# A two-layer graph attention kernel: layer 0 with keys on partitions, from inputs transposed on the host

## The edit

The host also passes x and adj transposed, and the weight matrices other than the folded pair transposed. Layer 0 is computed with keys on partitions: xT comes from DMA, w = M xT takes the place of g, s0 is already the transposed score tile, the exponential's bias is per key, and the mask is the transposed adj. So the transposes of x and of the masked exponentials on TensorE are gone, and the hi and lo parts are made from SBUF tiles. The row sums are now a column of a0: v0_hi has a column of ones and one of zeros, a0 is 258 columns wide and uses one PSUM bank per row block, and its reciprocals are taken just before h0. xT_hi and xT_lo are double buffered, w shares a PSUM bank with the second half of a0 and waits for h0, and v1 no longer waits for p0T_lo. The orders on all engines are rewritten.

```diff
 TENSOR_ORDER = """
-transpose:0
-scores:0 v1
-scores:1 transpose:1 g
-scores:2 x1T transpose:2 attend_last r
-scores:3 q
-scores:4 transpose:3 s0
-scores:5 k transpose:4 v0 transpose:5
-scores:6 y p0T
-scores:7 transpose:6 transpose:7 xT attend_first a0
+scores:0 transpose:0
+scores:1 transpose:1 w v1
+scores:2 x1T
+scores:3 transpose:2 attend_last r transpose:3 q s0
+scores:4 k transpose:4
+scores:5 transpose:5 v0
+scores:6 y
+scores:7 transpose:6 attend_first transpose:7 a0
 """
 SCALAR_ORDER = """
-copy:0
-exp:0 g copy:1 x1T
+copy:0 copy:1 copy:2
+exp:0 w x1T
 exp:1
-exp:2 q copy:2 r copy:3
-exp:3 oT p0 k copy:4 v0
-exp:4 copy:5
-exp:5 p0T xT copy:6
+exp:2 r copy:3 q oT p0
+exp:3 k p0T copy:4 v0
+exp:4 copy:5 xT
+exp:5 copy:6
 exp:6 copy:7
 exp:7
 """
 VECTOR_ORDER = """
 copy:0
 mask:0 stats0 rsum
-mask:1 norm0 v1 g x1T
-mask:2 rows copy:1
-mask:3 q oT copy:2 copy:3
-mask:4 p0m copy:4 k
-mask:5 copy:5 v0 copy:6
-mask:6 h1 p0T stats1
-mask:7 copy:7 xT h0
+mask:1 norm0 copy:1 v1 w
+mask:2 x1T copy:2
+mask:3 copy:3 rows oT q
+mask:4 copy:4 p0m
+mask:5 k copy:5
+mask:6 v0 h1 copy:6 p0T
+mask:7 xT stats1 h0 copy:7
 """
 GPSIMD_ORDER = """
 neg:0 rstd0
-neg:1 x1_plus rsum_wide x_plus
+neg:1 rsum_wide
 neg:2
-neg:3
-neg:4 oT_lo
-neg:5
+neg:3 x1_plus oT_lo
+neg:4
+neg:5 x_plus
 neg:6
 neg:7 rstd1 norm1
 """
 
...
 SETUP = ("m0", "biases", "wv0", "wq1", "wk1", "wv1", "wo1", "out_bias")
 SPLIT = tuple(name for name in SETUP if name not in ("biases", "out_bias"))
+BY_TENSOR = ("m0", "biases", "out_bias")
...
-    -1: "g setup:wk1 x1T setup:wv1 setup:wo1 q s0 k v0 setup:out_bias p0T xT a0",
+    -3: "setup:m0 setup:biases",
+    -2: "w s0 v0 a0",
+    -1: "w x1T q s0 k v0 setup:out_bias a0",
 }
 SCALAR_FILL = {
-    -3: "xT setup:m0",
-    -2: "g setup:wv0 p0 v0 p0T setup:wq1 xT",
-    -1: "g setup:wk1 x1T setup:wv1 q setup:wo1 p0 k v0 p0T xT",
+    -3: "xT setup:m0 setup:wv0",
+    -2: "w p0 xT v0 p0T setup:wq1 setup:wk1",
+    -1: "w setup:wv1 setup:wo1 x1T q p0 k v0 p0T xT",
 }
 VECTOR_FILL = {
-    -3: "xT setup:m0 setup:biases",
-    -2: "g setup:wv0 rows p0m v0 p0T setup:wq1 xT h0",
-    -1: "stats0 norm0 g setup:wk1 x1T rows setup:wv1 q setup:wo1 p0m k v0 p0T setup:out_bias xT h0",
+    -3: "xT setup:m0 setup:biases setup:wv0",
+    -2: "w rows p0m xT v0 p0T setup:wq1 setup:wk1 h0",
+    -1: "stats0 norm0 w x1T setup:wv1 setup:wo1 rows q p0m k v0 p0T xT setup:out_bias h0",
 }
+GPSIMD_FILL = {
+    -2: "x_plus",
+    -1: "rstd0 x_plus",
+}
...
-        xT_hi, xT_lo = sb("xT_hi", [C, N], F32R), sb("xT_lo", [C, N], F32R)
-        g_hi, g_lo = sb("g_hi", [C, N], F32R), sb("g_lo", [C, N], F32R)
-        v0_hi, v0_lo = sb("v0_hi", [C, D], F32R), sb("v0_lo", [C, D], F32R)
+        xT_hi, xT_lo = ([sb(f"{n}{i}", [C, N], F32R) for i in range(2)] for n in ("xT_hi", "xT_lo"))
+        w0_hi, w0_lo = sb("w0_hi", [C, N], F32R), sb("w0_lo", [C, N], F32R)
+        v0_hi, v0_lo = sb("v0_hi", [C, D + 2], F32R), sb("v0_lo", [C, D + 2], F32R)
...
-        sum0, rsum0 = sb("sum0", [C]), sb("rsum0", [C])
+        rsum0 = sb("rsum0", [C])
...
-        v1_ps, r_ps, k_ps, p0T_ps = [work[0]] * 4
-        g_ps, q_ps, v0_ps, xT_ps = [work[1]] * 4
-        x1T_ps, s0_ps, y_ps, a0_ps = [work[2]] * 4
-
-
-        x_landed, adjf_landed, adjh_landed = ([sem(f"{n}{i}") for i in range(2)] for n in ("x_landed", "adjf_landed", "adjh_landed"))
+        v1_ps, r_ps, k_ps = [work[0]] * 3
...
                 if t.peeled and t.offset == -1:
                     load_layer1()
                 if nxt.valid:
+                    if t.peeled and t.offset == -3:
+                        load_layer0()
                     if (nxt + (-2)).started:
-                        sp.wait_ge(xT_full, (nxt + (-2)).count())
-                        sp.nop(nofuse=True)
+                        sp.wait_ge(xT_hi_done, (nxt + (-2)).count())
+                        sp.wait_ge(xT_lo_done, (nxt + (-2)).count())
+                    sp.nop(nofuse=True)
+                    load_xT(nxt)
+                    if (nxt + (-2)).started:
+                        sp.wait_ge(p0m_done, (nxt + (-2)).count())
+                    sp.nop(nofuse=True)
+                    load_adj(nxt, adjT, adj_front, adjf_landed)
+                    if (nxt + (-2)).started:
                         sp.wait_ge(row_dot_done, (nxt + (-2)).count(C))
                         sp.wait_ge(x_plus_done, (nxt + (-2)).count())
                     sp.nop(nofuse=True)
                     load_x(nxt)
-                    if t.peeled and t.offset == -3:
-                        load_layer0()
-                    if (nxt + (-2)).started:
-                        sp.wait_ge(p0m_done, (nxt + (-2)).count(C))
-                    sp.nop(nofuse=True)
-                    load_adj(nxt, adj_front, adjf_landed)
                 if mid.valid:
                     if (mid + (-2)).started:
...
+            nc.gpsimd.memset(f32(v0_hi[:, :, D:D + 1]), 1.0).then_inc(consts_made, 1)
+            nc.gpsimd.memset(f32(v0_hi[:, :, D + 1:]), 0.0).then_inc(consts_made, 1)
+            nc.gpsimd.memset(f32(v0_lo[:, :, D:]), 0.0).then_inc(consts_made, 1)
...
-                    if front.started:
-                        pe.wait_ge(v0_lo_done, front.count())
-                    transposes(xT_ps, x_sb[coming.parity]).then_inc(xT_full, 1)
-
-                def front_g():
+                def front_w():
                     wait_setup(pe, front, "m0")
+                    pe.wait_ge(xT_hi_done, front.count())
                     pe.wait_ge(xT_lo_done, front.count())
-                    for a in range(C):
-                        mm = three_passes(g_ps[:, a, :], (w_hi["m0"], w_lo["m0"]), (xT_hi, xT_lo), slice(a * P, (a + 1) * P))
-                    mm.then_inc(g_full, 1)
+                    if mid.started:
+                        pe.wait_ge(h0_done, mid.count(C))
+                    for a in range(C):
+                        mm = three_passes(w_ps[:, a, :], (w_hi["m0"], w_lo["m0"]), (xT_hi[front.parity], xT_lo[front.parity]),
+                                          slice(a * P, (a + 1) * P))
+                    mm.then_inc(w_full, 1)
...
+                    pe.wait_ge(w_lo_done, front.count(C))
                     if mid.started:
                         pe.wait_ge(q_lo_done, mid.count(C))
                     for a in range(C):
...
 
                 def heads_v1():
                     wait_setup(pe, t, "wv1")
-                    pe.wait_ge(p0T_lo_done, mid.count())
+                    if tail.started:
+                        pe.wait_ge(k_lo_done, t.count(C))
                     for a in range(C):
                         mm = three_passes(v1_ps[:, a, :], (x1T_hi, x1T_lo), (w_hi["wv1"], w_lo["wv1"]), slice(a * P, (a + 1) * P))
                     mm.then_inc(v1_full, 1)
-
-                def front_p0T():
-                    if mid.started:
-                        pe.wait_ge(k_lo_done, mid.count(C))
-                    transposes(p0T_ps, p0m, lambda c: pe.wait_ge(p0m_done, front.count(C, c + 1))).then_inc(p0T_full, 1)
...
                     for c in range(C):
-                        mm = three_passes(a0_ps[:, c, :], (p0T_hi, p0T_lo), (v0_hi, v0_lo), slice(c * P, (c + 1) * P))
+                        mm = three_passes(a0_ps[c][:, 0:D + 2], (p0T_hi, p0T_lo), (v0_hi, v0_lo), slice(c * P, (c + 1) * P), slice(0, D + 2))
                     mm.then_inc(a0_full, 1)
...
-                act.wait_ge(setup_ps_full, SETUP.index(name) + 1)
+                if name == "m0":
+                    act.wait_ge(setup_ps_full, 1)
+                elif name == "wv0":
+                    act.wait_ge(value_landed, 16 * 2)
+                else:
+                    act.wait_ge(layer1_landed, 16 * LAYER1_LOADS)
                 for a in range(C):
-                    last = nc.scalar.copy(by_parts(name, w_hi[name][:, a, :]), by_heads(name, setup_ps[name][:, a, :]))
+                    last = nc.scalar.copy(by_parts(name, w_hi[name][:, a, :]), by_heads(name, setup_src[name][:, a, :]))
...
-                    act.wait_ge(xT_full, coming.count())
-                    nc.scalar.copy(xT_hi[:], xT_ps[:]).then_inc(xT_hi_done, 1)
-
-                def front_g():
+                    act.wait_ge(xT_landed[coming.parity], coming.count_of_parity())
+                    if mid.started:
+                        act.wait_ge(s0_full, mid.count())
+                        act.wait_ge(v0_full, mid.count())
+                    nc.scalar.copy(xT_hi[coming.parity][:], xT_sb[coming.parity][:]).then_inc(xT_hi_done, 1)
...
                     act.wait_ge(row_bias_done, front.count())
                     act.wait_ge(s0_full, front.count())
+                    if mid.started:
+                        act.wait_ge(p0m_done, mid.count())
                     for c in range(C):
                         nc.scalar.activation(p0[:, c, :], s0_ps[:, c, :], ACT.Exp, bias=row_bias[:, c:c + 1]).then_inc(p0_done, 1)
 
                 def front_p0T():
```

(113 more changed lines are left out.)

61 lines of the change are left out of this document (27 added, 34 removed).

## The computation

```python
# x: (32, 256, 256), adj: (32, 256, 256), float32
def _L0_gnn_ref(x, adj, Wq_w, Wq_b, Wk_w, Wk_b, Wv_w, Wv_b):
    query = jnp.einsum('bnd,od->bno', x, Wq_w) + Wq_b
    keyt = jnp.einsum('bnd,od->bno', x, Wk_w) + Wk_b
    value = jnp.einsum('bnd,od->bno', x, Wv_w) + Wv_b
    weight = jnp.einsum('bqd,bkd->bqk', query, keyt)
    weight = adj * jnp.exp(weight)
    weight = weight / jnp.sum(weight, axis=2, keepdims=True)
    return jnp.einsum('bqk,bkd->bqd', weight, value)

def _L1_gnn_ref(x, adj_matrix, bond_matrix, Wq, bq, Wk, bk, Wv, bv, Wo, bo, seq_len):
    # y = x W^T + b for q, k, v, cut into 8 heads of 32
    scores = jnp.einsum('bhqd,bhkd->bhqk', q, k) * SCALE
    scores = scores * (adj_matrix + bond_matrix)[:, None, :, :]
    attn = jax.nn.softmax(scores, axis=-1)
    ctx = jnp.einsum('bhqk,bhkd->bhqd', attn, v)
    return jnp.einsum('bse,fe->bsf', ctx, Wo) + bo

x = _layernorm(x + _L0_gnn_ref(x, adj, ...))
x = _layernorm(x + _L1_gnn_ref(x, adj, adj, ..., 256))
```

## The kernel as it stood

| what | before |
|---|---|
| median of three runs | 751.3 us |
| span of the profiled execution | 753.6 us |
| TensorE matmul (PE) busy | 703.3 us, 93% |
| TensorE weight load (PEld) busy | 635.2 us, 84% |
| VectorE (DVE) busy | 645.7 us, 86% |
| ScalarE (ACT) busy | 563.9 us, 75% |
| GpSimd (POOL) busy | 318.5 us, 42% |
| DMA, share of its engines | 53.7% on the main queue, 102.28 MB |
| chain that ended last, by engine | PE 42%, DVE 17%, ACT 13%, issue 13%, POOL 11% |

### Profiler output for the unedited kernel

How to read it: one execution, slowest core, us unless ns; L and a number is a source line. 1 busy time by engine, 2 the same in 40 slices (tenths; PEclk the granted TensorE clock), 3 DMA queues, 4 the chain that set the end, 5 groups by cost and what they waited for, 6 DMA issues and landing times.

```text
span 753.6 us, 22516 instructions
## 1 busy us (share of the span) xinstructions
PE 703.3 (93%) x6192; PEld 635.2 (84%) x6192; DVE 645.7 (86%) x2289; ACT 563.9 (75%) x1677; POOL 318.5 (42%) x711
## 2 busy tenths in 40 slices
PE   6789999999999999999999999999999999999783
PEld 6778898888889988888898888889888888988661
DVE  1788989999998999999899999989999999999761
ACT  2457888777778887777878777788878778788672
POOL 1123533454454345545434454543445454344433
PEclk9999999999999999999999999999999999999997
DMA  5166555546665454666555456655545665554440
GB/s 167 43 155 155 130 136 142 138 130 162 167 156 127 129 138 130 155 167 163 129 126 138 130 149 167 167 127 132 138 130 141 167 167 131 133 139 100 122 117 29
DMA packets 79445, 103.06 MB, mean 137 GB/s; under 512 B 11840, under 2 KB 46656, under 8 KB 79424
## 3 DMA queue, kind: packets, MB, share of 16 engines
q1 hardware_dynamic: 78608, 102.28, 53.7%
q10 hardware_dynamic: 816, 0.53, 0.2%
HBM read 27.27 MB, written 8.39 MB: 47 GB/s over the span
## 4 chain that ended last, share of the span: by engine, by line
PE 42%; DVE 17%; ACT 13%; issue 13%; POOL 11%; DMA 1%; SPq 1%; POOLq 1%; DVEq 1%; ACTq 0%
PE work L491 20%; PE pT_ps L500 7%; ACT probs L725 5%; POOL rstd L411 5%; PE oT_ps L570 4%; DVE masked L853 4%; DVE x L974 4%; PE work L500 4%; PE score_ps L587 3%; POOL out L423 3%; PE work L646 3%; ACT pT L732 2%; ACT parts L769 1%; ACT p L779 1%; DVE p0T_lo L834 1%
## 5 line engine op out<-in xcount | busy, mean ns | idle before, releaser
L725 ACT ACTIVATE probs<-masked,neg_max 128x256 f32<-128x256 f32 x512 | 257.2, 509 | 81.8 <-POOL neg_max L431 61.6
L431 POOL TENSOR_SCALAR neg_max<-row_max 128x2 f32<-128x2 f32 x256 | 56.1, 219 | 369.5 <-DVE row_max L853 362.2
L853 DVE CUSTOM_DVE_ANT_0 masked<-score_ps,adj_heads 128x256 f32<-128x256 f32 x512 | 195.2, 419 | 10.1 <-PE score_ps L587 6.1
L500 PE MATMUL pT_ps<-ident,probs 128*128 128x128 f32 x1024 | 149.6, 273 | 1.8 <-ACT probs L725 1.0
L500 PEld LDWEIGHTS pT_ps<-ident,probs 128*128 128x128 f32 x1024 | 116.8, 140 | 4.9 <-issue 1.2
L587 PE MATMUL score_ps<-stacks 128*128 128x256 f32 x512 | 113.6, 304 | 2.8 <-DMA stacks<-parts 2.7
L732 ACT COPY pT<-pT_ps 128x512 f32<-128x512 f32 x192 | 114.2, 595 | 2.6 <-PE pT_ps L500 2.5
L725 ACT ACTIVATION_READ_ACCUMULATOR probs<-masked,neg_max 128x1 f32 x512 | 100.0, 195 | 0.0
L587 PEld LDWEIGHTS score_ps<-stacks 128*128 128x128 f32 x512 | 78.4, 191 | 3.7 <-DMA stacks<-parts 2.5
L500 PE MATMUL work<-ident,x 128*128 128x128 f32 x256 | 47.6, 289 | 27.4 <-DVE x L974 22.0
L570 PE MATMUL oT_ps<-pT,v 128*32 128x256 f32 x1024 | 69.2, 388 | 0.7 <-ACT pT L732 0.7
(11 more groups left out here) (130 smaller groups left out, 2215.1 us busy)
## 6 DMA issues: line engine op xcount, KB each, us to landing
stacks<-parts SPq DMA_DIRECT2D x512, 128.0 KB, 2.3
x<-in_x SPq DMA_DIRECT2D x32, 256.0 KB, 2.8
adj_front<-in_adj SPq DMA_DIRECT2D x32, 256.0 KB, 3.0
adj_heads<-in_adj SPq DMA_DIRECT2D x32, 256.0 KB, 3.4
out_x<-out SPq DMA_DIRECT2D x32, 256.0 KB, 2.3
wk_sb<-in_L_gnn_Wk_w ACTq DMA_DIRECT2D x1, 256.0 KB, 4.0
wq_sb<-in_L_gnn_Wq_w SPq DMA_DIRECT2D x1, 256.0 KB, 4.3
wv_sb<-in_L_gnn_Wv_w ACTq DMA_DIRECT2D x1, 256.0 KB, 5.1
```

The costliest lines, as they stand in the source:

```text
L431: nc.gpsimd.tensor_scalar(neg_max[:, h, :], row_max[:, h, :], -SCALE, 0.0, ALU.mult, ALU.add).then_inc(neg_max_done, 1)
L500: mm = nc.tensor.transpose(dst[:, a, c * P:(c + 1) * P], src[:, c, a * P:(a + 1) * P], ident[:])
L725: nc.scalar.activation(probs[h % RING][:, c, :], masked[h % RING][:, c, :], ACT.Exp, bias=neg_max[:, h, c:c + 1], scale=SCALE, accum_out=r ...
L853: nc.vector.tensor_tensor_reduce(masked[h % RING][:, c, :], score_ps[h % 2][:, c, :], adj_heads[g.parity][:, c, :], 1.0, LOWEST, ALU.mult, ...
```

## Timing with the edit

New time over old: 0.973, so faster.

The changed kernel takes 731.2 us (median of four runs, 729.4 to 734.3) against 751.4 us for the kernel before (four runs, 751.1 to 752.4): a ratio of 0.973, 95% interval 0.970 to 0.977, 20 us less. The forecast was 726 us with a range of 714 to 740.

The account below looks back on a forecast made before the run. The prediction took TensorE to bound the kernel where the change acts: 751.3 - 28 (removed transposes) + 6 (charge on the loop over h0) - 3 (weight transposes, shorter start) = 726 us, 80% range 714 to 740.

Parts of the forecast that it names:

- The removed transposes: Eight TensorE transposes per graph, of x and the masked exponentials, claimed to save 0.89 us a graph, 28 us over 32 graphs.
- What is kept in the steady part: Removed transpose time less a charge of 0.2 us a graph, 6 us in all, for later reciprocals and w's wait.
- the wait of w for h0: The next w product needs h0 done; counted with the reciprocals before h0 in a charge of 0.2 us a graph.
- The rival: Loop a0, reciprocals, h0, norm, x1T already bounds the period; 0.3 us a graph added, about 760 us; slower: chance 0.07.
- the share: VectorE's work per graph: 19.8 us in a period near 21.0, a share of 94%.
- a duration: Layer 0's mask on VectorE: one operation over 512 elements, like the 681 ns remainder, instead of two of 443 ns.
- a credit: At the kernel's ends: 3 us saved for weight transposes and the shorter start.

## Looking back

### Why the prediction was right

**The main cause.** The kernel is 20 us faster because TensorE no longer makes eight transposes per graph on its serial path: its own work (the distance between two graphs less its wait for x, the normalised h0) falls from 20.83 to 20.09 us a graph, 0.74 us, and the distance between graphs, the period, from 21.88 to 21.20 us. With eight transposes per graph put back the kernel takes 744.6 us, so 13 of the 20 us go. This is more than the transposes' doing alone. The kernel before with the new orders and all its transposes keeps a period of 21.91 us, so the orders alone give nothing there; the changed kernel with GpSimd's old order has 21.57 us and takes 743.5 us, so without that order 12 of the 20 us are lost. The removal makes the room, and the new order of GpSimd lets it be used. These shares overlap, and no run has the removal with all the old orders, so they can't be divided further.

**The removed transposes: right.** The prediction put them at 0.89 us a graph, from two groups of four at 0.44 and 0.45 us in the chain of waits. The changed kernel with eight transposes put back in the same place has 0.87 us more of its own work. Between before and after it is 0.74: p0T and xT took 0.36 and 0.53 us up to the next matmul, 0.89 together, but other groups now take longer, since the distance from one matmul to the next also depends on what follows. Four transposes take 0.35 us, but 0.53 ahead of the attention products, and where xT once stood ahead of those, a head's transposes do now.

**What is kept in the steady part: the sum right by luck, its reason wrong.** The prediction charged 0.2 us a graph to the loop a0, h0, norm, x1T and so forecast 0.69 kept; 0.68 was measured. Of the 0.21 us not kept, 0.15 are TensorE's own work as above and only 0.06 are more waiting for x. For the charge it named the reciprocals between a0 and h0, and the wait of w for h0. Neither is it. Without the reciprocals the kernel takes 731.7 us, the same; TensorE waits for h0 ahead of w for 1.3 us in the whole run. What holds x is GpSimd: after, it takes up h0's statistics 0.70 us after they are there, as it is still at the output norm of another graph, which waits for VectorE. In the chain of waits after, VectorE's work fills the 7 us from TensorE's sixth score product of a step to the statistics for that norm; TensorE's work behind that product, where the transposes were, is not in it. With the output norm moved behind the variance step, 0.86 us a graph are freed and the kernel takes 707.5 us. With those statistics one place earlier in VectorE's order, which only starts the output norm sooner, it takes 723.3 us. The prediction had no term for GpSimd.

**The rival: half right in mechanism, wrong in size.** It said that a loop over the layer norm already bounds the period and that removed transposes only turn into waiting for x, 760 us. TensorE's wait for x grew by 0.06 us a graph only, and the remainders made from SBUF alone, which it took to be slower, took 682 and 688 ns instead of 681 and 686. But the eight transposes put back cost 0.34 us a graph out of 0.87 (744.6 us): beyond that, a loop does bound, but it leads over VectorE and GpSimd's output norm, not over a0 and h0. In the kernel before, the two loops were level: GpSimd took the statistics up 0.16 us after they came, the least seen, and had been idle for only 0.11 us.

**Missing from the sum: the orders.** No term stood for them. They pull both ways. GpSimd's x1_plus no longer runs beside the two halves of x, which fall from 733 to 575 ns, and VectorE's statistics for GpSimd's output norm (stats1), now behind xT, make that norm later. With all transposes kept they cancel in the period, and the kernel is shorter at its ends: it takes 747.3 us, ratio 0.991.

**VectorE: the share right, a duration wrong.** The mask of layer 0 was forecast at about 681 ns for 512 elements and took 1043, about as long as the two fused operations and their reads before (2 x 0.526 us). VectorE works 284 of 300 us, 95%, where 94% was forecast; that is 20.1 us a graph instead of 19.8. The longer mask costs the path nothing, as far as the waits show: behind it VectorE still waits 0.18 us for TensorE's sixth score product, and with the mask at 688 ns and GpSimd's old order it waits 0.67 us there. Behind that wait its work is on the path.

**The ends: a credit not shown.** The result is 5 us above the forecast, and nearly all of it is here. The prediction credited 3 us for weight transposes and the shorter start. But a period 0.68 us shorter over 31 intervals makes about 21 us, more than the 20.2 measured, so nothing of the 3 us is left. In the profiled executions the first a0 is 2.5 us earlier, while the next four intervals between a0 products gain 0.4 us together instead of 2.7. The stretch from 15 to 50 us, before and then after, in the columns of the other stretches (the last but two is TensorE's granted clock):

```profile
15.00:50.00 35.00, 27.95 (x198) 25.05 (x197) 24.59 (x74) 14.37 (x37) 5.57 (x11) 0.95 0.28 68
```

```profile
15.00:50.00 35.00, 26.33 (x155) 23.62 (x153) 22.23 (x66) 13.31 (x35) 3.61 (x8) 0.76 0.33 84
```

The granted clock is at 1.2 instead of 2.4 GHz for 17 us after and for 3.4 us before, with TensorE less busy in this stretch (26.3 against 28.0 us). That the 2.3 us are lost to it is argued from these rows; no run tests it. Nor are the 2.5 us at the first a0 shown to come from the change. The clock differs in the start too: before, the 256-column matmuls from 13.6 to 15.7 us start 0.21 us apart (its first record of the clock is at 17.3 us), after, those from 11.0 to 12.0 us 0.12 us apart. Five kernels made from the changed one have its start, and their first a0 comes at 21.0 us in the one whose matmuls are 0.12 us apart so early, and at 23.7 to 25.2 us in the four where they are 0.21 us apart at 13 us. By the profiled executions the kernels differ by 25.5 us, by the medians by 20.2; the profiled execution of before is a long one (a span of 753.6 us against a median time of 751.4), so no value is given for the drain.

### What to carry to other kernels

When work is taken off the busiest engine, ask which loop closes next: list what the helper engine does between the statistics and the step that needs them, because an in-order engine busy with another graph's output delays the one short operation on the path. An engine that looks idle (GpSimd at 46%) can hold the path; move its long, unhurried work behind the short, awaited one. And price reorderings as terms of their own, by which long operations they put side by side.

### What the runs showed of the hardware

VectorE operations that work from SBUF alone and GpSimd's long operations get in each other's way, and the one that begins second pays (x1_plus, rsum_wide and oT_lo are such operations of GpSimd). A half of x (128x256, one tensor from SBUF, scalars per partition) took 733 ns in the kernel before, with GpSimd's x1_plus beside it, 575 after, with rsum_wide, and 429 with the output norm late. These are means: a half that began 0.16 us or more ahead of the GpSimd operation took 410 to 416 ns, one that began behind it, or within 0.05 us of it, 703 to 921. The mask after, with both inputs in SBUF, took 1080 ns where oT_lo had begun (that took 1292) and 688 without it. In the kernel before it was the other way round: the second of the mask's two operations began 0.08 us ahead of oT_lo and kept its 426 ns, and oT_lo took 1472. Even row_bias, two elements wide, took 229 ns alone and 582 behind x1_plus. Operations that read PSUM kept their time: the masking of head scores took 414 to 420 ns on average, behind a long GpSimd operation or alone, oT_sb 678 ns beside x1_plus and 681 without.

By the Trainium skill, SBUF — State Buffer, section Who interferes with whom, VectorE and GpSimd share a pair of SBUF ports: a VectorE instruction with two SBUF inputs contends with a GpSimd instruction that reads SBUF, and so does one in a 2-port mode, which tensor_scalar can enter; whichever starts first keeps the pair. The durations above agree with it. Whether x ran in such a mode no run here shows.
